# Attention's ramp turns spread over slots 12 to 41 of the first feed-forward phase

### Which function is being tuned?

```python
x = x + 0.5 * ffn(layernorm(x), ...)
x = x + attention(layernorm(x), ...)     # 16 heads of 8
x = x + 0.5 * ffn(layernorm(x), ...)

def ffn(x, W_gate, We_gate, We_in, We_out):
    probs = softmax(h @ W_gate)
    topw, topi = top_k(probs, 2)          # weights normalised to a sum of 1
    for each expert e:                    # w_full: the weight of e for each token, 0 if not chosen
        hid = silu(h @ We_gate[e]) * (h @ We_in[e])
        res += hid @ We_out[e] * w_full[:, e]

def attention(x, Wqkv, bqkv, Wo, bo):
    qkv = (x @ Wqkv.T + bqkv).reshape(B, H, S, 3 * hd)    # reshaped, not transposed
    attn = softmax(q @ k.T / sqrt(hd))
    return (attn @ v).reshape(B, S, D) @ Wo.T + bo
```

### What does the change do?

The ramp begins at slot turn 12 instead of 20, one part in each slot turn: turn -4 in slot turns 12 to 19, turn -3 in 20 to 27, turn -2 in 28 to 35, and turn -1 in 36 to 41, where the last one (after the last slot's output products) has its parts 5, 6 and 7. GpSimd's parts (`rest`, the chain that makes 1/sqrt of the variance, and `xa_lo`, the low part of the transposed tile) stand behind sends 12, 20, 28, 36 and 16, 24, 32, 39. SyncE reads the results of tile 3 at the end of turn -2 instead of in turn -1. No slot of this phase is in a loop any more.

```diff
--- before.py
+++ after.py
@@ -286,12 +286,9 @@
         EARLY = 12
 
 
-        RAMP = {20: (-4, (0, 1)), 21: (-4, (2, 3)), 22: (-4, (4, 5)), 23: (-4, (6, 7)),
-                24: (-3, (0, 1)), 25: (-3, (2, 3)), 26: (-3, (4, 5)), 27: (-3, (6, 7)),
-                28: (-2, (0, 1)), 29: (-2, (2,)), 30: (-2, (3,)), 31: (-2, (4, 5)), 32: (-2, (6,)), 33: (-2, (7,)),
-                34: (-1, (0,)), 35: (-1, (1,)), 36: (-1, (2,)), 37: (-1, (3,)),
-                38: (-1, (4,)), 39: (-1, (5,)), 40: (-1, (6,)), 41: (-1, (7,))}
-        LOOPS = (2, SLOTS // RING - 1)
+        RAMP = {12 + 8 * t + part: (t - 4, (part,)) for t in range(4) for part in range(8)}
+        RAMP[SLOTS + 1] = (-1, (5, 6, 7))
+        LOOPS = (0, SLOTS // RING - 1)
 
         def wait_low_part(eng, e):
             if e in LO_DVE:
@@ -482,7 +479,6 @@
                 if ok(c + 1):
                     max_read(it, c + 1)
                 if it is None and c == -1:
-                    results(it, 3)
                     sp.wait_ge(ffn[0].outp, SLOTS)
                 if ok(c + 3):
                     qk_read(it, c + 3)
@@ -495,7 +491,7 @@
                     out_read(it, c - 1)
                 if ok(c + 3):
                     fill_qz(it, c + 3, 2)
-                if it is None and c in (-4, -3):
+                if it is None and c in (-4, -3, -2):
                     results(it, c + 5)
                 if it is None and c == TILES:
                     publish(sp, 1, 0, 8)
@@ -629,10 +625,11 @@
             for c in range(3):
                 fetch(None, c + ahead)
                 send(None, c)
-            with pool.Fori(0, LOOPS[f]) as it:
-                for c in range(3, RING + 3):
-                    fetch(it, c + ahead)
-                    send(it, c)
+            if LOOPS[f]:
+                with pool.Fori(0, LOOPS[f]) as it:
+                    for c in range(3, RING + 3):
+                        fetch(it, c + ahead)
+                        send(it, c)
             for c in range(3 + RING * LOOPS[f], SLOTS):
                 if c + ahead < SLOTS:
                     fetch(None, c + ahead)
@@ -699,10 +696,10 @@
 
             def ramp(c):
 
-                if c in (19, 23, 27, 34):
-                    rest(None, (19, 23, 27, 34).index(c))
-                if c in (21, 25, 30, 38):
-                    xa_lo(None, (21, 25, 30, 38).index(c))
+                if c in (12, 20, 28, 36):
+                    rest(None, (12, 20, 28, 36).index(c))
+                if c in (16, 24, 32, 39):
+                    xa_lo(None, (16, 24, 32, 39).index(c))
             return ramp, turn
 
 
@@ -812,12 +809,13 @@
 
             for c in range(-1, 4):
                 turn(None, c)
-            with eng.Fori(0, LOOPS[f]) as it:
-                for c in range(4, 4 + RING):
-                    turn(it, c)
+            if LOOPS[f]:
+                with eng.Fori(0, LOOPS[f]) as it:
+                    for c in range(4, 4 + RING):
+                        turn(it, c)
             for c in range(4 + RING * LOOPS[f], SLOTS + 2):
                 turn(None, c)
-                if piece is not None:
+                if piece is not None and c in RAMP:
                     t, parts = RAMP[c]
                     for part in parts:
                         piece(None, t, part)
```

### Where does the old version spend its time?

One profiled execution on the slowest core, in us unless ns is written; L12 is line 12 of the kernel. 1 busy time (PEld: TensorE's weight loads), 2 busy tenths in 40 slices (PEclk: granted clock), 3 DMA queues, 4 the chain that ended last, 5 costly groups with the idle time before them and its releaser, 6 DMA issues.

```text
span 633.6 us, 12828 instructions
## 1 busy us (share of the span) xinstructions
PE 535.6 (85%) x3502; PEld 372.4 (59%) x3503; DVE 444.1 (70%) x1036; ACT 367.8 (58%) x691; POOL 282.9 (45%) x626
## 2 busy tenths in 40 slices
PE   5976999887898899999999999998422999999960
PEld 4744889775686544444554544444211888888850
DVE  6694666643877788888888888876476566666646
ACT  2663555533353688888888888789200555555530
POOL 5018888855763312222222222111102688888840
PEclk9688999977998899999999999999855899999995
DMA  8542111132220334444544444311200111111106
GB/s 274 165 147 76 56 54 46 47 91 64 72 64 26 101 88 106 110 116 114 134 114 106 108 108 104 88 26 43 75 27 6 33 47 46 41 46 46 45 27 199
DMA packets 107901, 52.04 MB, mean 82 GB/s; under 512 B 72977, under 2 KB 94865, under 8 KB 107857
## 3 DMA queue, kind: packets, MB, share of 16 engines
q1 hardware_dynamic: 102736, 41.00, 24.9%
q0 software_dynamic: 5120, 10.50, 5.2%
HBM read 30.89 MB, written 20.58 MB: 81 GB/s over the span
## 4 chain that ended last, share of the span: by engine, by line
PE 36%; POOL 21%; DVE 17%; issue 15%; DMA 7%; ACT 3%; POOLq 1%; SPq 0%; DVEq 0%; ACTq 0%
PE PVB L1462 9%; POOL big L604 9%; PE S L1434 8%; POOL y_tok L614 6%; DVE mx L1210 5%; PE ST L1447 5%; PE ST L1413 2%; POOL carrier L602 2%; POOL row_now L590 2%; DVE x_sb L972 2%; PE ST L1397 1%; PE ST L1405 1%; PE ST L1399 1%; PE ST L1398 1%; DMA att_hop<-o_sb 1%
## 5 line engine op out<-in xcount | busy, mean ns | idle before, releaser
L1210 DVE TENSOR_REDUCE mx<-S 128x1 f32<-128x512 f32 x256 | 169.8, 682 | 29.2 <-PE S L1434 28.0
L835 ACT ACTIVATE big<-ST 128x1024 f32<-128x1024 f32 x128 | 130.5, 1021 | 31.3 <-PE ST L1447 29.6
L1434 PE MATMUL S<-stack,qz 128*128 128x512 f32 x256 | 112.3, 446 | 10.6 <-DVE mx L1210 5.5
L1150 DVE TENSOR_TENSOR big<-ST,big 128x512 f32<-128x512 f32 x80 | 55.2, 691 | 53.5 <-ACT big L793 38.1
L1434 PEld LDWEIGHTS S<-stack,qz 128*128 128x128 f32 x256 | 48.2, 191 | 72.7 <-DVE mx L1210 46.3
L604 POOL DMA_INDIRECT big<-x_tok,row_now x80 | 80.4, 1005 | 13.8 <-issue 13.4
L614 POOL DMA_INDIRECT y_tok<-big,row_now x80 | 80.1, 1001 | 12.5 <-issue 9.9
L1447 PE MATMUL ST<-stack,kz 128*128 128x512 f32 x256 | 82.5, 405 | 0.5 <-ACT big L835 0.3
L797 ACT ACTIVATE stack<-ST 128x512 fp32r<-128x512 f32 x80 | 47.9, 599 | 45.5 <-PE ST L1405 45.5
L1153 DVE TENSOR_TENSOR stack<-ST,stack 128x512 fp32r<-128x512 f32 x80 | 55.3, 691 | 26.3 <-ACT stack L797 26.3
L1462 PE MATMUL PVB<-big,xn_v 128*32 128x512 f32 x512 | 67.8, 604 | 0.1
(11 more groups left out here) (208 smaller groups left out, 945.0 us busy)
## 6 DMA issues: line engine op xcount, KB each, us to landing
stack<-qk_hop SPq DMA_DIRECT2D x16, 512.0 KB, 4.1
qk_hop<-qk_hl SPq DMA_DIRECT2D x96, 64.0 KB, 2.0
big<-in_w_gate_up SPq DMA_DIRECT2D x8, 512.0 KB, 3.7
att_hop<-o_sb SPq DMA_DIRECT2D x16, 256.0 KB, 4.3
qz<-qk_hop SPq DMA_DIRECT2D x64, 48.0 KB
big<-in_w_down SPq DMA_DIRECT2D x8, 256.0 KB, 4.5
yg<-y_tok SPq DMA_DIRECT2D x16, 128.0 KB, 2.1
nd<-att_hop SPq DMA_DIRECT2D x32, 64.0 KB, 2.1
```

Of the source, the lines that this page charges most:

```text
L835: act.activation(prob[:, cp, b, :, :].rearrange("p c s -> p (c s)"), ST[k % 2][:, :], ACT.Exp, scale=HD ** -0.5).then_inc(a_exp, 1)
L1210: dve.tensor_reduce(mx[:, c % 2, u:u + 1], SB[u % 2][:, :], X, ALU.max).then_inc(a_max, 1)
L1434: pe.matmul(SB[u % 2][:, :], qz[:, b, P * ch:P * (ch + 1)], k_st(r), start=True, stop=True).then_inc(a_s, 1)
```

### How fast was the old version?

| quantity | before |
|---|---|
| median of 3 runs | 636.09 us (635.02 to 636.47) |
| profiled execution, own time | 635.35 us |
| its span | 633.6 us |
| TensorE busy | 535.6 us, 85% |
| VectorE busy | 444.1 us, 70% |
| ScalarE busy | 367.8 us, 58% |
| GpSimd busy | 282.9 us, 45% |
| mean granted TensorE clock | 0.918 |

### Did it help?

New time over old: 0.964, so faster.

| quantity | before | after |
|---|---|---|
| median | 635.56 us (633.83 to 636.47, 4 runs) | 612.43 us (611.68 to 613.70, 4 runs) |
| ratio | 1 | 0.964, 95% interval 0.9611 to 0.967 |
| profiled execution, own time | 635.35 us | 613.70 us |
| its span | 633.6 us | 611.9 us |
| PE / DVE / ACT / POOL busy | 535.6 / 444.1 / 367.8 / 282.9 us | 528.2 / 443.4 / 367.1 / 282.2 us |

The kernel is 23.1 us faster. VectorE, ScalarE and GpSimd do the same work in both; what went away is waiting, and TensorE time at the lower clock.

A forecast was written before the change was run, and what follows sets the result against it. GpSimd's 2.89 us per slot was taken as the limit: slots 12 to 35 in 76 us instead of 99.9, 24 us less; giving back about 2, 2 and another 2 leaves 18 us, so 618 us, between 611 and 627.

The forecast's parts named there:

- GpSimd sets the slot's pace at 2.89 us: First feed-forward phase: one slot per 2.89 us, with GpSimd as the limit.
- its variance chain shifts the sends: In the ramp, GpSimd's variance chain delays the sends by 2.4 us, which stays while GpSimd is the limit.
- Both stalls of TensorE for xa's low part go, with the clock loss: Turns -4 and -3: waits up to 2.9 us each go, as qk products come one slot later; together 13 us.
- twice 6.5 us: Turns -4 and -3: a 9.45 us step is 6.5 us too long, and twice that is 13 us.
- The read of tile 3's results is early enough at the end of turn -2: Read issued a turn earlier, no longer behind the maxima's round trip, for which VectorE waited 4.17 us.
- Slot 12 to slot 35 in 76 us: Ramp slots 12 to 28 in 52.0 us, 28 to 35 in 23 us plus 1: 76 instead of 99.9.
- the two variance chains were priced at 2.9 us each: Slots 12 to 28: 2 x 2.9 us for GpSimd's chains, added to 16 steps x 2.89.
- What is given back at the end, 4 us and another 2 for small waits: About 2 us for tile 3's chain behind slot 36, 2 for two parts after the last slot, 2 for small waits.
- The way to a slower kernel, new places that line up with waits across engines: Turns -4 to -1: four stalls of 6.5 us, extra parts bare on the end: about 640 us; slower 0.05.

### Why was the prediction right, and where its sizes were off?

The main cause of the 23.1 us: in the ramp of the kernel before (the first steps of attention, put between the last slots of the first feed-forward phase), instructions stood too close behind what they need from another engine, and since each engine takes its instructions in order, the slot pipeline stood still with them. Two such places were shown by putting them back into the changed kernel. One is the q and k products in the same slot as the evacuation of `xa`, the transposed, normalised tile that they read: with turns -4 and -3 in pairs of parts the kernel took 622.28 us, and with the q and k products of each of these turns moved one slot later and nothing else 613.55 us, against 612.43 us for the changed kernel. The other is the late read of tile 3's results: put back alone, the kernel took 620.27 us. By the ratios the two are worth 0.0143 and 0.0135 of the 0.036 gained, or some 9 us each. The remaining 5 us or so are not shown by putting anything back; the slot loop, which the change wrote out, is a likely place (see below).

Step by step:

- **GpSimd sets the slot's pace at 2.89 us, and its variance chain shifts the sends (the scatters of the slots' results, one per slot) by 2.4 us: right.** In the kernel after, the steps between sends behind its chains in turns -4, -3 and -2 are 5.3, 5.3 and 5.4 us, and those that nothing else touches 2.9 us. This cost was in both kernels and remains.
- **Both stalls of TensorE for xa's low part go, with the clock loss: right.** The steps of 9.4 and 9.2 us are gone, and no wait for it is left in the trace. After a wait of 2.8 us the step between sends was 9.2 to 9.4 us where the matmuls came back at 1.2 GHz, 8.2 us where they came back at 2.4 GHz and fell 1.3 to 1.8 us later, and 6.6 us where they stayed at 2.4 GHz: 6.3 to 6.6, 5.3 and 3.7 us above the pace. So "twice 6.5 us" is its price in the profiled execution, not in each: returned to the changed kernel, the two cost 9 to 10 us in the medians. The other way round, moving the q and k products of these turns one slot later in the kernel before gained 5.7 us in the medians (630.16 against 635.82 us, ratio 0.9899) and 8.1 us in the spans of the profiled executions; the steps of 9.4 and 9.2 us became 3.3 and 3.9 us. The Trainium skill, on "TensorE: Matmul & The Clock Gate", Part 1 ("What's actually happening"), calls the window by which the clock is set free-running, not restarted by the kernel. The traces are in line with that, as the same wait of 2.82 us led to 0.63 us per matmul in the kernel before and to 0.39 us in the one with its slot loop written out; as these are two kernels, they don't prove it.
- **Why a wait of one part stops whole slots.** After the 2.8 us wait for xa's low part the step between two sends was 9.2 us, and it was 3.3 us when the waiting part stood one slot later, with the wait gone. On "PSUM — Partial Sum Buffer", section "Engine vs sequencer instructions", the Trainium skill says that the queues of ScalarE, VectorE and GpSimd are strictly first in, first out and that matmuls start in program order; the trace agrees, as ScalarE and VectorE waited 3.8 and 4.4 us behind the same products in the kernel before.
- **The read of tile 3's results is early enough at the end of turn -2: right, its size perhaps too low.** VectorE's wait of 4.2 us was forecast to go and went: the read is issued 11.8 us ahead of its use. Put back, it cost 4.6 us in the sends of slots 35 to 39 in the trace, and by the medians 8 to 9 us, with intervals that allow about 4 to 13. In that trace TensorE also waits 2.8 us for the row maxima behind it and comes back with matmuls of 0.63 us, so part of the price is the clock again.
- **Slot 12 to slot 35 in 76 us: too short by 4 us.** It took 80.2 us (99.9 before). From slot 12 to 28 it was 55.0 us for 52. Four things there were not in the sum. Behind the variance chain of turn -4 a gather comes late, so TensorE waits 1.8 us for it, starts again at 2.4 GHz and falls to 1.2 GHz within 1.1 us; that step was 4.1 us instead of 2.9. GpSimd's own low part of `xa`, 0.48 us, lengthens the steps to slots 17 and 25 to 3.3 us, since GpSimd sets the pace. Behind the evacuation of the q and k products, 0.6 us of VectorE, the steps to slots 18 and 26 are 3.2 and 3.3 us. And behind the first row maxima those to slots 27 and 28 are 3.35 us. (In the kernel with the q and k products earlier, behind denser parts, the step to slot 26 is 2.89 us, and those to 27 and 28 are 3.35 us all the same.) Against this, the two variance chains were priced at 2.9 us each and took 2.4. The other 1.2 us are in slots 28 to 35 (25.2 us for 24).

TensorE's timeline of the kernel after at that gather, length of each behind its start:

```profile
108.06 0.30 PE L1389 MATMUL PVB<-ident,big 128*128 128x128 f32 x1 [1.78 <-DMA big<-x_tok,row_now]
108.18 0.50 PE L1395 MATMUL ST<-w_exp,xT_split 128*128 x1
108.52 0.40 PE L1396 MATMUL ST<-w_exp,xT_split 128*128 x1
108.75 0.55 PE L1397 MATMUL ST<-w_exp,xT_split 128*128 x1
109.09 0.63 PE L1395 MATMUL ST<-w_exp,xT_split 128*128 x1
```

- **What is given back at the end, 4 us and another 2 for small waits: too much.** The sends of slots 35 to 39 took 0.7 us more than before (11.5 instead of 10.8), and from the last send to the first matmul of turn 0 it is 3.4 us instead of 3.0. The two extra parts fill a wait of 2.1 us for the load of `stack` that was there before and is gone. The two errors, 24 us of gain that were 19.7 and 6 us given back that were 1.1, cancel: from slot 12's send to that matmul the kernel gained 18.6 us (113.7 to 95.1), where 18 were forecast. That they meet so closely is luck.
- **The way to a slower kernel, new places that line up with waits across engines: it did not happen.** Of TensorE's waits from 98 to 230 us in the kernel after the longest is the 1.8 us for the gather, and all that are listed come to 5.0 us; before, those for `xa`, `xn_t`, the maxima and `stack` came to 15.9 us.
- **The last 4 to 5 us lie behind the ramp and were not forecast.** They are why the result, 612.4 us, lies close to the lower end of the range of 611 to 627. In the profiled executions slot 12 comes 1.3 us later, and 4.4 us are gained behind turn 0's start, 2.2 of them between the last two residuals of attention. The GpSimd timeline there, first before, then after:

```profile
452.79 0.45 POOL L686 TENSOR_TENSOR x_sb<-x_sb,oA 128x128 f32<-128x128 f32 x1
...
462.21 0.45 POOL L686 TENSOR_TENSOR x_sb<-x_sb,oA 128x128 f32<-128x128 f32 x1
```

```profile
434.16 0.45 POOL L683 TENSOR_TENSOR x_sb<-x_sb,oA 128x128 f32<-128x128 f32 x1
...
441.35 0.45 POOL L683 TENSOR_TENSOR x_sb<-x_sb,oA 128x128 f32<-128x128 f32 x1
```

  The distance is 9.4 us in one and 7.2 us in the other, and the store of attention's last tile lands after 4.3 and after 2.0 us. In the six other kernels' profiled executions it is between 5.7 and 7.6 us, also in the one that differs from the kernel before in two parts' places only (7.6 us). So these 2.2 us are probably of that one execution and not of the change. The rest of the run behind the last send of the first phase took 422.6 and 423.1 us in the two kernels that keep the slot loop, and 418.6 to 420.2 us in five of the six without it; in the sixth, profiled in its slowest execution at a mean granted clock of 0.914, it took 424.8 us.
- **Writing out the slot loop** had no term in the prediction. Done alone to the kernel before it gave a ratio of 0.9935 (0.9894 to 0.9976), 1.5 to 6.7 us, while the slots that had been in the loop kept their pace; at a like granted clock its executions were some 5 to 6 us faster. That is the size of what the two returned causes leave over, but the loop was not put back into the changed kernel, and what it would act by is open.
- **Spreading the last two turns** beyond the early read was not tried by itself. With turns -4 and -3 alone spread the ratio was 0.981; of the rest, down to 0.964, the early read accounts for most (0.9775 to 0.964).

### What carries over to other kernels?

When side work is threaded into a pipeline whose engines run in order, count for each of its steps how many slots lie between it and the engine that feeds it, with the feeder's own delays counted in: one step moved by one slot was worth 8.7 us here. Look also for loads queued behind an unrelated round trip. And price a TensorE wait with and without the fall of the clock that may follow it: here the same 2.8 us of waiting cost 3.7 to 6.6 us. When a change also writes out a loop, measure that part alone: here it was worth 1.5 to 6.7 us by itself.

### What did the runs show of the hardware?

- An idle time of 2.8 us on TensorE had three outcomes: matmuls at 1.2 GHz from the first one on (0.63 us each), matmuls that started at 2.4 GHz and fell 1.3 to 1.8 us later, and matmuls that stayed at 2.4 GHz (0.39 us each). The send step across the stall was 9.2 to 9.4, 8.2 and 6.6 us. Even behind 1.78 us of idle time the matmuls, back at 0.40 us at first, fell to 0.63 us within 1.1 us.
- On GpSimd an addition or multiplication on one column takes 0.2 us, a power 0.58 us, and an indirect DMA of 128 rows 1.0 us of the engine. Two of those DMAs, three small operations and the gaps of 0.15 us ahead of the DMAs make the pace of 2.89 us.
